# Writing out the middle groups of two attention stages that a loop ran

### What is the reference?

```python
x = L0_attn_x
x = _layernorm(x + _L0_attn_ref(x, Wq, Wk, Wv, Wo, gamma, beta, Wg1, Wg2))      # lightning attention, 16 heads of 8, chunks of 128
x = _layernorm(x + _L0_ffn_ref(x, gate_w, gate_bias, expert_gate, ...))         # 32 experts, 8 of them per token, one shared
x = _layernorm(x + _L1_attn_ref(x, Wq, Wk, Wv, Wo))                             # causal linear attention, 16 heads of 64
x = _layernorm(x + _L1_ffn_ref(x, gate_w, gate_bias, Wg, Wu, Wd, ...))          # 16 experts, 4 of them per token, one shared

# first attention, per chunk:   scores = (q k^T) * mask;  o = scores v + lam_q * (q kv);  kv = lam_c * kv + (k * lam_k)^T v
# second attention, per token:  S += k v^T;  z += k;  y = (q S) / (q z + eps)
```

### Which lines change?

In stages 0 and 2 the middle groups are produced by a Python loop: groups 2 to 5 stand in the program one after the other, with constants for the group number. Stages 1 and 3 keep the `Fori` loop. This holds for TensorE, ScalarE, VectorE and GpSimd, which share `schedule`. The functions called are the same, in the same order.

```diff
--- before.py
+++ after.py
@@ -182,9 +182,13 @@
         else:
             main(stage, 0, 0, lambda u: None)
         main(stage, 1, 1, hooked(stage, stage, 0, 0))
-        with eng.Fori(0, (NG - 4) // 2) as b:
-            main(stage, b * 2 + 2, 0, hooked(stage, stage, b * 2 + 1, 1))
-            main(stage, b * 2 + 3, 1, hooked(stage, stage, b * 2 + 2, 0))
+        if stage % 2 == 0:
+            for g in range(2, NG - 2):
+                main(stage, g, g % 2, hooked(stage, stage, g - 1, 1 - g % 2))
+        else:
+            with eng.Fori(0, (NG - 4) // 2) as b:
+                main(stage, b * 2 + 2, 0, hooked(stage, stage, b * 2 + 1, 1))
+                main(stage, b * 2 + 3, 1, hooked(stage, stage, b * 2 + 2, 0))
         main(stage, NG - 2, 0, hooked(stage, stage, NG - 3, 1))
         main(stage, NG - 1, 1, hooked(stage, stage, NG - 2, 0))
```

### What does the profiler show before the change?

The page is one execution under the profiler, slowest core; times in us unless marked ns, Lnnn a source line. Parts: engine busy times, 40 slices in busy tenths (PEclk is TensorE's granted clock), DMA queues, the critical chain, the costliest instruction groups (busy, mean ns, idle before and its releaser), DMA issues.

```text
span 1598.0 us, 25811 instructions
## 1 busy us (share of the span) xinstructions
PE 1491.2 (93%) x8816; PEld 1165.8 (73%) x8816; DVE 977.9 (61%) x2358; ACT 599.9 (38%) x1115; POOL 393.3 (25%) x385
## 2 busy tenths in 40 slices
PE   8999899998899999997999989888999999889997
PEld 5666576766577777775978787868787878657775
DVE  4666666666755555555667565747575757475553
ACT  2111110114444444445343434343434343344443
POOL 2211111122455555551000000000000000145654
PEclk9999999999999999999999999999999999899999
DMA  7000000000000000001000000000000000000000
GB/s 270 1 1 1 1 0 0 1 1 0 1 1 1 1 0 0 1 1 45 1 1 1 1 2 1 2 2 1 1 2 1 1 1 1 1 1 14 14 14 14
DMA packets 3938, 16.10 MB, mean 10 GB/s; under 512 B 1544, under 2 KB 1552, under 8 KB 3088
## 3 DMA queue, kind: packets, MB, share of 16 engines
q1 hardware_dynamic: 3824, 14.63, 2.5%
HBM read 12.53 MB, written 2.10 MB: 9 GB/s over the span
## 4 chain that ended last, share of the span: by engine, by line
PE 75%; DVE 14%; issue 6%; ACT 3%; POOL 1%; DVEq 0%; DMA 0%; POOLq 0%; ACTq 0%; SPq 0%
PE bank L454 10%; PE bank L456 10%; PE bank L455 10%; PE bank L517 6%; PE bank L641 5%; PE bank L497 5%; PE bank L649 4%; PE bank L706 4%; PE bank L638 4%; PE bank L567 3%; PE bank L676 2%; PE bank L622 2%; PE bank L656 2%; PE bank L670 2%; PE bank L715 1%
## 5 line engine op out<-in xcount | busy, mean ns | idle before, releaser
L1014 DVE TENSOR_TENSOR ft<-fs,bank 128x512 f32<-128x512 f32 x192 | 132.0, 688 | 182.8 <-PE bank L456 175.7
L1259 POOL TENSOR_TENSOR h_lo<-y_or_h,h_hi 128x512 fp32r<-128x512 f32 x144 | 185.8, 1293 | 198.9 <-ACT h_hi L766 198.9
L840 ACT ACTIVATE fs<-bank 128x512 f32<-128x512 f32 x208 | 124.5, 598 | 261.7 <-PE bank L456 261.7
L454 PE MATMUL bank<-x_hi,w_hi 128*128 128x512 f32 x480 | 209.6, 437 | 7.1 <-issue 3.0
L456 PE MATMUL bank<-x_hi,w_lo 128*128 128x512 f32 x480 | 191.7, 399 | 0.0
L455 PE MATMUL bank<-x_lo,w_hi 128*128 128x512 f32 x480 | 190.7, 397 | 0.0
L641 PE MATMUL bank<-v,probs 128*128 128x65 f32 x1024 | 142.3, 262 | 0.0
L1326 POOL TENSOR_TENSOR rstd<-var,minus_half 128x4 f32<-128x4 f32 x32 | 32.5, 1017 | 427.1 <-DVE var L1221 427.1
L641 PEld LDWEIGHTS bank<-v,probs 128*128 128x128 f32 x1024 | 134.7, 192 | 0.0
L850 ACT ACTIVATE fs<-bank 128x512 f32<-128x512 f32 x128 | 78.7, 615 | 143.5 <-PE bank L456 142.9
L517 PE MATMUL bank<-probs,arena 128*128 128x128 f32 x1024 | 123.5, 276 | 0.7 <-DVE probs L960 0.7
(11 more groups left out here) (157 smaller groups left out, 2881.8 us busy)
## 6 DMA issues: line engine op xcount, KB each, us to landing
w_ffn<-in_w SPq DMA_DIRECT2D x1, 3264.0 KB, 22.4
XT<-in_x SPq DMA_DIRECT2D x1, 2048.0 KB, 11.0
out<-XT SPq DMA_DIRECT2D x8, 256.0 KB, 2.0
w_ffn<-in_w SPq DMA_DIRECT2D x1, 1728.0 KB, 7.1
w<-in_w SPq DMA_DIRECT2D x1, 1536.0 KB, 7.8
w<-in_sel SPq DMA_DIRECT2D x1, 1152.0 KB, 15.6
cst<-in_cst SPq DMA_DIRECT2D x1, 1024.0 KB, 6.6
w2o<-in_w2o SPq DMA_DIRECT2D x1, 512.0 KB, 7.7
```

Source lines behind the costliest of these rows:

```text
L454: pe.matmul(out_, w, x, start=start, stop=False)
L840: act.activation(fs[:, s % 2, :], bank[s % 2][:, :], ACT.Silu).then_inc(f_s[i], 1)
L1014: dve.tensor_tensor(dst, fs[:, s % 2, :], bank[2 + s % 2][:, :], ALU.mult).then_inc(f_t[i], 1)
L1259: pool.tensor_tensor(h_lo[:, s % 3, :], fh[s % 3], h_hi[:, s % 3, :].bitcast(F32), ALU.subtract).then_inc(f_hl[i], 1)
```

### How fast was the old version?

| | |
|---|---|
| median of 3 runs | 1596.91 us (1596.76 to 1597.52) |
| the profiled execution's own time | 1599.8 us, span 1598.0 us |
| PE busy | 1491.2 us (93%) |
| DVE busy | 977.9 us (61%) |
| ACT busy | 599.9 us (38%) |
| POOL busy | 393.3 us (25%) |
| chain that ended last | PE 75%, DVE 14%, issue 6%, ACT 3%, POOL 1% |
| granted TensorE clock, mean | 0.976 |

### What happened to the run time?

New time over old: 0.9829, so faster.

| | before | after |
|---|---|---|
| median of 4 runs | 1597.22 us (1596.76 to 1599.79) | 1570.80 us (1568.45 to 1571.59) |
| ratio | | 0.9829, 95% interval 0.9812 to 0.9846 |
| span of the profiled execution | 1598.0 us | 1568.5 us |
| granted TensorE clock, mean | 0.976 | 0.984 |
| PE busy | 1491.2 us | 1479.2 us |

The kernel became 1.7% faster, 26.4 us by the medians. The direction was right and the gain was larger than forecast.

A forecast was written before the change was run, and what follows sets the result against it. TensorE was taken to set the pace in both attention stages. Savings of 8.45 us in the first and 13.86 us in the second, together 22.3, take 1596.91 to about 1574.6 us; predicted 1575 us, between 1570 and 1580.

The forecast's parts named there:

- price the middle groups by their written-out neighbours: Both attention stages: four middle groups will take four times a written-out neighbour's time, saving 8.45 us and 13.86 us.
- the second stage's term: Second attention stage, middle groups: 331.12 us becomes 317.26 us, four at the neighbours' mean of 79.32, saving 13.86 us.
- the clock would rise: Second attention stage, middle groups: granted clock 0.96 against the neighbours' 0.98, expected to rise when the pauses go.
- The turn: Each engine's turn back, once per attention stage: part of the loss, VectorE standing 2.76 us in one, TensorE 3.00 in the other.
- The rest is slower issue inside the groups: Middle groups, both attention stages: loss beyond the turns is slower issue and, in the second, lower clock; no separate size.
- The rival of the forecast: Eight written groups each pause about 5 us for straight code: 40 us added against 22.3 saved, about 1615 us; slower 0.02.

### Why was the prediction right in direction and short in size?

The forecast was 1575 us, between 1570 and 1580, from 1596.91 us. The time is 1570.80 us in the median and 0.9829 of the time before (0.9812 to 0.9846), which makes 1569.6 us of the 1596.91, just below the range.

- **The method: price the middle groups by their written-out neighbours.** Right as a mechanism. In the first attention stage the four middle groups were to take 178.28 us and took 177.96, from 186.73. Little of this was lost elsewhere: TensorE shows no pause at the seams of the straight code.
- **The size of the second stage's term: wrong, and this is the step that failed.** The forecast took 79.32 us, the mean of the two written-out neighbours, as the price of a middle group, and got a saving of 13.86 us. The four groups took 77.48, 79.12, 77.48 and 79.13 us, 313.21 together, and saved 17.91 us from 331.12, 4.05 us more. The forecast noted that the neighbours had run at a granted clock of 0.98 and that the clock would rise, and then kept their 79.32 us in the sum: in both of them the clock had fallen once. An undisturbed group takes 77.48 us, a group with one fall 1.65 us more. For the same reason the neighbours, which the forecast left as they were, gained 3.68 us (79.22 and 79.41 us before, 77.48 and 77.47 after). In the traces these two amounts, 7.73 us, are more than the whole miss (29.5 us gained, 22.3 forecast); by the ratio the miss is 5.0 us (1574.6 forecast, 1569.6 measured).
- **Where the falls come from.** In each middle group of the second attention stage TensorE waits for VectorE's mask products of the third chunk, 1.93 us in written-out groups and 3.5 to 4.0 us in the loop. Behind the wait the same 16 matmuls take 2.06 us at full speed and up to 3.84 us when the clock has fallen to the lower of its two levels (1.2 GHz of 2.4: a granted clock of 0.50). With VectorE's routing parts moved behind those products the wait was gone, all seven groups from the second on took 76.6 us at a granted clock of 1.00, and the kernel 1557.79 us. The Trainium skill, "TensorE: Matmul & The Clock Gate", Part 1, says that the window in which the chip watches TensorE runs freely and does not start with the kernel; the trace agrees, as the same wait of 1.93 us was followed by a fall in one group and by none in the next.
- **What was luck.** In the traces of the kernel before, the changed kernel and three of its variants (the loop with one pass and no turn, the counts put back, the first stage alone written out), written-out groups of the second attention stage have this wait of 1.93 us nineteen times, and eleven times a fall follows: both times in the neighbours from which the forecast was priced, two of four times in the middle groups that it was to price. Of the sixteen waits of 3.3 to 4.0 us in the same traces fifteen were followed by a fall. So a shorter wait was followed by a fall less often, and as the same code does either, how many falls one execution has is partly chance.
- **The turn.** The forecast counted it as a part of the loss. It is 9.3 us of the kernel's time: with all four groups in the loop's body and one pass through it, the kernel took 0.9942 (0.9926 to 0.9959) of the time before. Of this the trace of the kernel before shows 5.76 us as pauses, VectorE idle for 2.76 us at one turn and TensorE for 3.00 us at the other, with nothing else to wait for that the profile shows; the rest was not followed. The Trainium skill, "Runtime: NRT & Kernel Launch", Instruction fetch mechanics, says that a taken branch to code that is not at hand stalls the engine until that code is fetched; the trace agrees so far as it shows these pauses, but no run shows the fetch to be their cause.
- **"The rest is slower issue inside the groups".** Right, but it named register values and counts in one breath. The counts are the main cause of the whole gain: with the semaphore counts put back behind the waits of VectorE and GpSimd, and nothing else of the loop, the changed kernel went from 1570.80 to 1585.65 us, 15.3 us by the ratios. A routing step of VectorE then starts 0.14 us after the one before, instead of 0.02; TensorE's wait grows from 1.93 us to between 3.31 and 3.46; and the clock falls behind it in all four groups. Of the 14.13 us that the second stage's middle groups lose, 8.45 are matmuls at the lower clock. The register values were worth 2.7 us by the ratios, which the intervals do not tell from nothing.
- **The rival of the forecast**, straight code that must be waited for at each group, about 1615 us, did not come: TensorE shows no such pause ahead of the written-out groups.

So by the ratios the gain splits into 9.3 us for the turns, 2.7 for the register values and 15.3 for the counts, each with an uncertainty of some 3 to 4 us. The traces put these parts in different places. The middle groups of the first stage took 186.73 us with the loop, 181.35 with its turn gone, 179.90 with the counts alone left, and 177.96 without them: there the turn is most of it. Those of the second took 331.12, 326.30, 327.34 and 313.21 us: there it is the counts. (The first step there is not clear of chance, as the same loop, untouched, took 326.18 us in the kernel whose first stage alone was written out.) VectorE's and GpSimd's counts were not separated; in the chain of waits it is VectorE's that stand. A loop that keeps the register values and drops the counts was not tried.

### What carries over to other kernels?

When a neighbouring stretch is taken as the price of a changed one, read its granted clock too: the floor is the stretch at 1.00 (here 77.48 us a group), and what lies above it may be a fall that can go or stay (1.65 us). A small delay on a helper engine (0.12 us a step) can cost the main engine more than it adds to its waits, if the clock of TensorE falls behind them: here the waits of the second stage's middle groups grew by 5.7 us and the groups by 14.13. Look for the longest single wait of a stage and at the duration of the same matmuls behind it. And when a loop is written out, separate what came with the loop, here a count behind each wait, from the loop itself: most of the gain can lie in the former.

### What did the runs show of the hardware that had not been expected?

- A separate semaphore count behind a wait costs VectorE 0.12 us per dependent step (0.14 against 0.02 us from the end of one step to the start of the next), far more than the 0.02 us that the count itself is shown with.
- A wait of TensorE of 1.93 us is followed by a fall of the granted clock in three of seven equal groups of the changed kernel and not in the other four; a fall costs 1.65 us. A wait of 3.47 us was once followed by none.
- Turning a loop back to its start, once in each of two stages, cost 9.3 us (6.6 to 11.8) in a kernel whose loop bodies last some 90 and 165 us.
